# Two fused transformer layers: zero rows behind each expert's last row, at a place read from a register, instead of a fill of all regions

## The chip, the cores and the metric

The kernel runs on one core of a Trainium2 chip, as one program. The metric is device microseconds of one execution. A profiled execution is the same program with the hardware profiler on; its span is from the first to the last instruction, and its own time is the span and what lies around it.

## The reference, cut to what matters

Two layers, each a gated cross attention and a gated mixture of experts, on 16 sequences of 128 rows with 128 features (2048 rows). `_sigmoid`, masks and setup are left out.

```python
x = x + tanh(g_xattn[0]) * xattn0(layernorm(x), ctx)      # 16 heads of 8
x = x + tanh(g_ffn[0])   * ffn0(layernorm(x))             # one shared + 8 routed experts, top 2
x = x + tanh(g_xattn[1]) * xattn1(layernorm(x), ctx)      # 16 heads of 64, causal
x = x + tanh(g_ffn[1])   * ffn1(layernorm(x))             # 8 experts, top 2

def ffn1(x, gate_w, gate_b, w1, b1, w2, b2):
    scores = softmax(x @ gate_w.T + gate_b)
    topk_scores, topk_idx = top_k(scores, 2)
    w = one-hot of topk_idx, weighted with topk_scores    # (rows, 8)
    out = zeros
    for i in range(8):                                    # a later expert overwrites an earlier one
        h = relu((x * w[:, i:i+1]) @ w1[i].T + b1[i])
        y = h @ w2[i].T + b2[i]
        out = where(w[:, i:i+1] > 0, y, out)
    return out
```

Since a later expert overwrites, each row of `ffn1` needs only the larger-numbered of its two experts: 2048 rows in all, spread unevenly over 8 experts.

## The kernel before

All is float32, apart from small counts in bfloat16. Three phases follow each other, with a barrier of all engines between them, which opens when every engine has issued its last instruction: `first_attention_phase` (`att`), `first_experts_phase` (`ffn`) and `second_layer_phase` (`lay`), which holds the second attention and the second experts. Each engine's order is written out by hand, and engines wait for each other through semaphores.

**First attention.** It runs over 16 batches in pairs (`PAIRS` is 8; the middle six are a hardware loop). For each batch PE projects the keys (L227, from `ctxT`), turns the normalized rows (L214), projects queries (L219) and values (L235), makes four groups of scores (L244), turns four groups of probabilities (L253) and multiplies with the values (L264). ACT takes the exponentials (L373), POOL scales by the sum (L446), DVE finds lows, copies and inverts.

SP's program there is one list. In the loop of the pairs it loads the context of the pair's two batches into two buffers (L197), each as soon as the values of the batch two before it are made (`v_made`), and behind the second it issues `experts_share(i)`: one expert's weights for the first experts (L185, L186), five tiles of row numbers for their slots (L188), and a fill of 17 tiles of the second layer's slots with zeros (L191). After the loop come the share of expert 0, the rest of the padding (L201), ten small loads for the second routing (L203) and the eight loads of the second attention (L205: weights, all contexts, masks; the last is `kept_bo`). The first experts' phase starts PE with keys and values of the second attention (L1568, L1571), behind `att1_in`, which counts those eight.

**Second experts.** `slots[1]` in DRAM has a region of `REGION` tiles of 128 rows for each expert; a row is 257 numbers (128 weighted inputs, the row's number, 128 values of the residual). Routing gives each row a slot, `run` holds the next free slot of each expert, and POOL writes the rows there with indirect DMAs (L1116, `scatter`). DVE then makes a plan of 23 tiles (L1406 to L1417: `expert` and `place` of each tile). SP reads `place` into a register for each tile (L716) and loads the tile (L721), the first after `scattered` has counted all 16 scatters. A tile's unused rows must be zero, since a zero row number sends their results to a place that nothing reads, and tiles beyond the last come from the 8 tiles behind the regions. The fills of L191 write these zeros over all 136 tiles; POOL waits for them (`zeros_in_slots`, L1151) before it scatters.

Of the kernel before, what the change touches and what calls it, by code (L numbers as in the profile page):

```python
# [16 lines left out]
I32 = mybir.dt.int32  # L17
# [4 lines left out]
B, S, D = 16, 128, 128  # L22
# [6 lines left out]
E = 8  # L29
# [7 lines left out]
GROUPS = 4  # L37
# [3 lines left out]

ROWS = (D + 2, 2 * D + 1)

REGION = B * S // 128
NO_ROW = 65536.0

NTILES = [(uses * B * S + E * 127) // 128 for uses in (2, 1)]
# [26 lines left out]
def rows(ap, m):  # L74

    return ap.unsqueeze(1).to_broadcast([ap.shape[0], m, ap.shape[1]])
# [26 lines left out]
def first_attention_phase(nc, k, w):  # L103
# [3 lines left out]
    with ExitStack() as ctx:  # L107
        t = Tools(nc, ctx, 'att0', k.used)
# [42 lines left out]
        zero_row_set = t.sem('zero_row_set')  # L151
# [19 lines left out]
        @block.sync  # L171
        def _(sp):
            sp.dma_start(k.x[:, 0:GB, :], w['xr'][:, 0:GB, :]).then_inc(x_in[0], 16)
            sp.dma_start(k.wk0[:, :], w['wk0']).then_inc(keys_in, 16)
            sp.dma_start(k.bqkv0[:, :], w['bqkv0']).then_inc(keys_in, 16)
            sp.dma_start(k.wq0[:, :], w['wq0']).then_inc(queries_in, 16)
            sp.dma_start(k.wv0[:, :], w['wv0']).then_inc(queries_in, 16)
            for g in range(1, GROUPS):
                sp.dma_start(k.x[:, GB * g:GB * g + GB, :], w['xr'][:, GB * g:GB * g + GB, :]).then_inc(x_in[g], 16)
            sp.dma_start(k.wo0[:, :, :], w['wo0']).then_inc(outputs_in, 16)  # L180
            sp.dma_start(k.bo0[:, :], w['bo0'].partition_broadcast(128)).then_inc(outputs_in, 16)
            pads = NTILES[0] // E

            def experts_share(e):
                sp.dma_start(k.wup[:, e, :], w['up0'][:, e]).then_inc(k.w_in[0], 16)  # L185
                sp.dma_start(k.wdn[:, e, :, :], w['down0'][:, e]).then_inc(k.w_in[0], 16)  # L186
                tiles = slice(pads * e, pads * e + pads) if isinstance(e, int) else bass.ds(pads * e, pads)
                sp.dma_start(k.slots[0].bitcast(I32)[tiles], w['padding0'][tiles]).then_inc(k.slots_set, 16)  # L188
                n = REGION + 1
                part = slice(n * e, n * e + n) if isinstance(e, int) else bass.ds(n * e, n)  # L190
                sp.dma_start(k.slots[1][part].rearrange('t s c -> s t c'), rows(k.zero_row[:, :], n)).then_inc(k.zeros_in_slots, 16)  # L191
            sp.wait_ge(zero_row_set, 1)
            with sp.Fori(1, PAIRS) as i:
                for par in range(2):
                    b, _p = batch(i, par)
                    sp.wait_ge(v_made, b - 1)
                    sp.dma_start(ctxT[par][:, :], w['ctxT'][b]).then_inc(ctx_in[par], 16)  # L197
                experts_share(i)
            experts_share(0)
            rest = slice(pads * E, NTILES[0])  # L200
            sp.dma_start(k.slots[0].bitcast(I32)[rest], w['padding0'][rest]).then_inc(k.slots_set, 16)  # L201
            for dst, src in [(k.router[:, :], w['router1']), (k.gate_b[:, :], w['gate_b4']), (k.iota8[:, :], w['iota8'].partition_broadcast(128)), (k.iota8_next[:, :], w['iota8_next'].partition_broadcast(128)), (k.region[:, :], w['region'].partition_broadcast(128)), (k.ids[:, :], w['idf']), (k.dump[:, :], w['dump']), (k.iota_tile[:, :], w['iota_tile'][0:NTILES[1]].partition_broadcast(128)), (k.edges[:, :], w['edges'].partition_broadcast(128)), (k.upto[:, :, :], w['upto'].partition_broadcast(128))]:
                sp.dma_start(dst, src).then_inc(k.route_in, 16)  # L203
            for dst, src in [(k.wk1[:, :], w['wk1']), (k.wv1[:, :], w['wv1']), (k.ctxT[:, :, :], w['ctxT'].rearrange('b d s -> d b s')), (k.causal[:, :], w['causal']), (k.hidden[:, :, :], w['mask'].partition_broadcast(128)), (k.wq1[:, :], w['wq1']), (k.wo1[:, :, :], w['wo1']), (k.bo1[:, :], w['bo1'].partition_broadcast(128))]:
                sp.dma_start(dst, src).then_inc(k.att1_in, 16)  # L205
# [401 lines left out]
def second_layer_phase(nc, k, w):  # L607
# [8 lines left out]
    OPS = 23  # L616
    tg = k.tg[:, 3:4]
    slots_dram, out_dram = k.slots[1], k.outs[1]

    with ExitStack() as ctx:  # L620
        t = Tools(nc, ctx, "lay1", k.used)
# [18 lines left out]
        slot = t.sb("slot", [128, B], I32)  # L640
        ones_row = t.sb("ones_row", [1, 128])
        run = t.sb("run", [128, E])
        counts, tiles, spare, ends = (t.sb(n, [128, E]) for n in ("counts", "tiles", "spare", "ends"))
        over, upto_tiles = t.sb("over", [128, E, B]), t.sb("upto_tiles", [128, E, E])
        past, past_spare = t.sb("past", [128, NT, E]), t.sb("past_spare", [128, NT, E])
# [31 lines left out]
        routed, e_ready, rank_made, rank_ready = t.sem("routed"), t.sem("e_ready"), t.sem("rank_made"), t.sem("rank_ready")  # L677
        weighted, tails_ready, route_set, scattered = (t.sem(n) for n in ("weighted", "tails_ready", "route_set", "scattered"))
        plan_own, plan_ready = t.sem("plan_own"), t.sem("plan_ready")
        tile_in, tile_out = [t.sem(f"tile_in{i}") for i in range(R)], [t.sem(f"tile_out{i}") for i in range(R)]  # L680
        xt_made, xt_ready, upb_ready, upw_ready, up_made, hT_ready, down_made, yb_ready, put_ready = (
            t.sem(n) for n in ("xt_made", "xt_ready", "upb_ready", "upw_ready", "up_made", "hT_ready", "down_made", "yb_ready", "put_ready"))
# [12 lines left out]

        first_kv_banks = [sc_ps[0][0], sc_ps[0][1], sc_ps[1][0], sc_ps[1][1]]

        @block.sync
        def _(sp):
            for g in range(1, GROUPS):  # L700
                load_outputs(sp, k, g)
            for b in range(KVB, B):
                q, n = b % KVB, KV_ORDER.index(b)
                sp.wait_ge(k.kv_stored[n % 2], 16 * (n // 2 + 1))
                sp.wait_ge(o_made, 2 * (b - KVB) + 2)
                sp.dma_start(k.kv_sb[q][:, :], k.kv[b]).then_inc(kv_in[q], 16)
                e = b - KVB
                if e < E:
                    sp.dma_start(k.wup[:, e, :], w["up1"][:, e]).then_inc(k.w_in[1], 16)
                    sp.dma_start(k.wdn[:, e, :, :], w["down1"][:, e]).then_inc(k.w_in[1], 16)  # L710
            sp.dma_start(k.b1[:, :, :], w["b1"]).then_inc(k.bias_in, 16)
            sp.dma_start(k.b2[:, :, :], w["b2"].partition_broadcast(128)).then_inc(k.bias_in, 16)

            sp.wait_ge(plan_ready, 2)
            for tile in range(NT):
                at = sp.value_load(place[0:1, tile:tile + 1], min_val=0, max_val=E * REGION + E - 1)  # L716
                if tile == 0:
                    sp.wait_ge(scattered, 16 * B)
                if tile >= R:
                    sp.wait_ge(tile_out[tile % R], 16 * (tile // R))  # L720
                sp.dma_start(xin[tile % R], slots_dram[at]).then_inc(tile_in[tile % R], 16)  # L721
            for r in range(R):
                sp.wait_ge(tile_out[r], 16 * len(range(r, NT, R)))
# [202 lines left out]
        def _(act):  # L926
# [72 lines left out]
            def weigh(b):  # L999
                act.wait_ge(routed, OPS * (b // GB) + 18)  # L1000
                nc.scalar.activation(k.rowbuf[:, b, 0:D], k.rowbuf[:, b, 0:D], ACT.Copy,
                                     scale=weight[:, b:b + 1]).then_inc(weighted, 1)
# [68 lines left out]
            route_exponentials(g)  # L1071
            for s in range(GB):
                weigh(GB * g + s)

            def take_x(tile):
                act.wait_ge(xt_made, tile + 1)
# [25 lines left out]
        def _(pool):  # L1102
# [32 lines left out]
            def step(b):  # L1135
                for g in range(U):
                    if b + 1 < B:
                        shift(b + 1, g)
                    if g == 0:
                        normalize(b, U - 1)  # L1140
                    elif b + 1 < B:
                        normalize(b + 1, g - 1)
                if b < 2:
                    deviations(b + 2)
                    add_base(b + 2)
                g, stage = b // GB - 1, b % GB
                if b == 2:
                    pool.wait_ge(z_added, GROUPS)
                    pool.wait_ge(k.route_in, 16 * 10)
                    nc.gpsimd.tensor_copy(k.rowbuf[:, :, D], k.ids[:, :]).then_inc(route_set, 1)  # L1150
                    pool.wait_ge(k.zeros_in_slots, 16 * E)  # L1151
                    pool.wait_ge(route_set, 4)
                if stage == 0 and g >= 0:
                    deviations(GROUPS + g)
                if stage < 2 and g >= 1:
                    for s in range(2 * stage, 2 * stage + 2):
                        scatter(GB * (g - 1) + s)
# [36 lines left out]
        def _(dve):  # L1194
# [50 lines left out]
            V = nc.vector  # L1245
# [156 lines left out]
                ins.then_inc(plan_own, 1)  # L1402
                dve.wait_ge(plan_own, made[0])

            dve.wait_ge(routed, OPS * GROUPS)
            plan(V.tensor_tensor(counts[:, :], run[:, :], k.region[:, :], ALU.subtract))  # L1406
            plan(V.tensor_tensor(over[:, :, :], wide(counts[:, :], B), rows(k.edges[:, :], E), ALU.is_gt))
            plan(V.tensor_reduce(tiles[:, :], over[:, :, :], AX, ALU.add))
# [574 lines left out]
```

## Time and profile before

| | |
|---|---|
| time before, median of 3 runs | 679.13 us (674.47 to 680.45) |
| own time of the profiled execution | 672.14 us |
| its span | 670.3 us |
| granted TensorE clock, mean | 0.912 of 2.4 GHz |
| PE busy | 565.2 us (84%) |
| DVE, ACT, POOL busy | 386.7, 369.5, 357.7 us |
| bytes moved by DMA | 78.14 MB, of which the eight fills are 17.9 MB |

The first attention takes the span's first 184 us, the first experts' phase up to about 355, the second attention up to about 585, and the second routing and experts the rest. Busy shares are means over stages with different limits; what bounds a stage is read from the waits and the timeline of that stage. All times in the rows are microseconds from the span's start, unless marked ns.

### The profile page before, as it was taken

Reading aid. Unit: us, or ns where it says so; the run is one execution under the profiler, and the core shown is the slowest. Engines: PE = TensorE matmul, PEld = TensorE weight load, DVE = VectorE, ACT = ScalarE, POOL = GpSimd, SP = SyncE. Lnnn points to the kernel's source line nnn. Section 1 sums busy time; section 2 is a strip of 40 time slices with the busy share of each in tenths; the row PEclk is TensorE's granted clock in tenths of the full one; section 3 lists DMA queues with packets and bytes.
Section 4 is the critical chain, followed back from the end, with each engine's and each line's share of the span. In section 5 each row is a group of like instructions: output and inputs, shape, how many; then the busy total and the mean of one; then the engine's idle time right before and its main releaser. Section 6 shows DMA issues by size and latency. Waiting matters only on the chain. (4 is left out here: it accounts for less than half of the span.)

```text
span 670.3 us, 14908 instructions
## 1 busy us (share of the span) xinstructions
PE 565.2 (84%) x4549; PEld 456.0 (68%) x4550; DVE 386.7 (58%) x1058; ACT 369.5 (55%) x1164; POOL 357.7 (53%) x363
## 2 busy tenths in 40 slices
PE   5688898889379999899997598999798798735996
PEld 3455565555265877899995487989688697624995
DVE  5566766668327310234323679897976987641664
ACT  4777877779035266334335456675456655521663
POOL 4854555455022772254554679884576668331444
PEclk9898988889679999899999799998898988955999
DMA  3156654559951178322214022533322310012231
GB/s 98 44 147 190 188 148 129 146 143 274 259 183 68 52 287 326 136 76 72 63 53 127 0 96 96 189 112 141 127 79 79 118 48 28 1 38 88 77 96 41
DMA packets 51610, 78.14 MB, mean 117 GB/s; under 512 B 7538, under 2 KB 40178, under 8 KB 48338
## 3 DMA queue, kind: packets, MB, share of 16 engines
q1 hardware_dynamic: 45186, 56.33, 28.2%
q10 hardware_dynamic: 2592, 12.78, 4.8%
q0 software_dynamic: 3776, 8.31, 3.7%
q8 instruction: 31, 0.51, 0.3%
q14 instruction: 25, 0.20, 0.1%
HBM read 38.63 MB, written 41.37 MB: 119 GB/s over the span
## 5 line engine op out<-in xcount | busy, mean ns | idle before, releaser
L446 POOL TENSOR_TENSOR att_probs<-att_probs,att_inv 128x512 f32<-128x512 f32 x64 | 66.4, 1039 | 64.4 <-DVE att_inv L517 64.3
L373 ACT ACTIVATE att_probs<-att_sc_ps,att_low 128x128 f32<-128x128 f32 x256 | 89.9, 379 | 2.5 <-DVE att_low L497 2.1
L1128 POOL TENSOR_TENSOR lay_probs<-lay_probs,lay_low 128x512 f32<-128x512 f32 x64 | 66.5, 1040 | 29.1 <-DVE lay_low L1221 28.6
L1133 POOL TENSOR_TENSOR lay_probs<-lay_probs,lay_inv 128x512 f32<-128x512 f32 x64 | 67.5, 1054 | 24.9 <-DVE lay_inv L1228 24.6
L244 PE MATMUL att_sc_ps<-att_kT,att_qT 128*128 128x512 f32 x128 | 75.6, 681 | 2.1 <-issue 1.2
L1763 POOL DMA_INDIRECT outs<-ffn_y,ffn_xin x39 | 37.6, 965 | 56.3 <-DVE ffn_y L1848 53.0
L1226 DVE TENSOR_REDUCE lay_total<-lay_probs 128x4 f32<-128x512 f32 x64 | 43.5, 680 | 31.8 <-ACT lay_probs L958 31.2
L1688 ACT ACTIVATE kept_kv<-ffn_bank 128x512 f32<-128x512 f32 x56 | 32.8, 597 | 49.8 <-PE ffn_bank L1568 36.6
L253 PEld LDWEIGHTS att_t_ps<-kept_ident,att_probs 128*128 128x128 f32 x256 | 32.4, 150 | 37.6 <-issue 27.5
L512 DVE COPY att_pT<-att_t_ps 128x512 f32<-128x512 f32 x64 | 43.8, 684 | 23.2 <-PE att_t_ps L253 23.1
L497 DVE TENSOR_REDUCE att_low<-att_sc_ps 128x4 f32<-128x512 f32 x64 | 44.2, 691 | 22.3 <-PE att_sc_ps L244 20.1
L970 ACT ACTIVATE lay_pT<-lay_t_ps 128x512 f32<-128x512 f32 x64 | 37.9, 592 | 34.4 <-PE lay_t_ps L779 34.4
L373 ACT ACTIVATION_READ_ACCUMULATOR att_probs<-att_sc_ps,att_low 128x1 f32 x256 | 56.1, 219 | 0.0
L779 PE MATMUL lay_t_ps<-kept_ident,lay_probs 128*128 128x128 f32 x256 | 43.4, 295 | 14.6 <-ACT lay_pT L970 11.0
L958 ACT ACTIVATE lay_probs<-lay_probs 128x512 f32<-128x512 f32 x64 | 40.0, 626 | 27.7 <-POOL lay_probs L1128 27.7
L1848 DVE TENSOR_SCALAR ffn_y<-ffn_bank,ffn_xin 128x128 f32<-128x128 f32 x39 | 13.7, 351 | 64.3 <-PE ffn_bank L1655 64.3
L1757 POOL DMA_INDIRECT slots<-ffn_rowbuf,ffn_slot x32 | 33.1, 1034 | 32.4 <-DVE ffn_slot L1815 23.0
L253 PE MATMUL att_t_ps<-kept_ident,att_probs 128*128 128x128 f32 x256 | 41.9, 289 | 6.7 <-POOL att_probs L446 4.2
L1218 DVE SCALAR_TENSOR_TENSOR lay_probs<-lay_sc_ps,kept_bias 128x512 f32<-128x512 f32 x64 | 43.4, 678 | 5.1 <-PE lay_sc_ps L768 5.1
L1221 DVE TENSOR_REDUCE lay_low<-lay_probs 128x4 f32<-128x512 f32 x64 | 43.9, 686 | 2.2
L779 PEld LDWEIGHTS lay_t_ps<-kept_ident,lay_probs 128*128 128x128 f32 x256 | 29.6, 148 | 22.2 <-issue 13.9
L1646 PE MATMUL ffn_bank<-ffn_xt,ffn_upw 128*128 128x128 f32 x312 | 42.6, 281 | 0.7 <-ACT ffn_xt L1719 0.7
(276 smaller groups left out, 1329.5 us busy)
## 6 DMA issues: line engine op xcount, KB each, us to landing
slots<-kept_zero_row SPq DMA_DIRECT2D x8, 2184.5 KB, 11.3
kv<-kept_kv ACTq DMA_DIRECT2D x12, 1024.0 KB
kept_kv<-kv SPq DMA_DIRECT2D x12, 1024.0 KB, 4.8
kept_wup<-in_up SPq DMA_DIRECT2D x16, 256.0 KB, 5.2
kept_wdn<-in_down SPq DMA_DIRECT2D x16, 256.0 KB, 5.3
kept_kv<-slots SPq DMA_DIRECT2D x23, 128.5 KB, 2.1
ffn_xin<-slots SPq DMA_DIRECT2D x39, 65.0 KB, 1.9
slots<-in_padding SPq DMA_DIRECT2D x8, 260.0 KB, 4.2
```

What stands on the lines that cost most here:

```text
L244: nc.tensor.matmul(sc_ps[g % SB][:, :, :].rearrange('p a b -> p (a b)'), qT[q][:, g, :], kT[q][:, :, :].rearrange('p a b -> p (a b)'), sta ...
L253: mm = nc.tensor.transpose(t_ps[g % TB][:, hh, :], probs[U * q + g][:, hh, :], k.ident[:, :])
L373: last = nc.scalar.activation(p[:, hh, :], src[:, hh, :], ACT.Exp, bias=low[U * q + g][:, hh:hh + 1], scale=-1.0, accum_out=total[U * q + ...
L446: nc.gpsimd.tensor_tensor(p, p, wide(inv[U * q + g][:, :], S), ALU.mult).then_inc(probs_ready, 1)
L497: nc.vector.tensor_reduce(low[U * q + g][:, :], sc_ps[g % SB][:, :, :], AX, ALU.min).then_inc(low_ready, 1)
L512: nc.vector.tensor_copy(pT[U * q + g][:, :, :], t_ps[g % TB][:, :, :]).then_inc(pT_ready, 1)
L779: mm = nc.tensor.transpose(t_ps[:, c, :], probs[U * (b % 2) + g][:, c, :], k.ident[:, :])
L1128: nc.gpsimd.tensor_tensor(p, p, wide(low[U * (b % 2) + g][:, :], S), ALU.subtract).then_inc(shifted, 1)
L1133: nc.gpsimd.tensor_tensor(p, p, wide(inv[U * (b % 2) + g][:, :], S), ALU.mult).then_inc(probs_ready, 1)
L1218: nc.vector.scalar_tensor_tensor(out=p, in0=sc_ps[half][r][:, :, :], scalar=-scale, in1=rows(k.bias[:, b, :], G), op0=ALU.mult, op1=ALU.ad ...
L1221: nc.vector.tensor_reduce(low[n][:, :], p, AX, ALU.min).then_inc(low_ready, 1)
L1226: nc.vector.tensor_reduce(total[n][:, :], probs[n][:, :, :], AX, ALU.add).then_inc(total_ready, 1)
```

## The change

The fills of all regions in the first attention go. What must be zero is now written in three places: behind the loop of the first attention SP zeroes only the 8 tiles behind the regions; after the second routing, when DVE knows where each expert's rows end, SP and ACT write 128 zero rows from there on, for the even and the odd experts (`put_pad`), with the row read from a register; and the first tile load waits for all of these. A region grows from 16 to 17 tiles, so that 128 rows behind a full one stay inside. POOL's wait for the fills goes.

```diff
-REGION = B * S // 128
+REGION = B * S // 128 + 1
@@ first attention, SP
-                n = REGION + 1
-                part = slice(n * e, n * e + n) if isinstance(e, int) else bass.ds(n * e, n)
-                sp.dma_start(k.slots[1][part].rearrange('t s c -> s t c'), rows(k.zero_row[:, :], n)).then_inc(k.zeros_in_slots, 16)
-            sp.wait_ge(zero_row_set, 1)
             with sp.Fori(1, PAIRS) as i:
...
             experts_share(0)
+            sp.wait_ge(zero_row_set, 1)
+            sp.dma_start(k.slots[1][E * REGION:].rearrange('t s c -> s t c'), rows(k.zero_row[:, :], E)).then_inc(k.zeros_in_slots, 16)
@@ second layer
+        def put_pad(queue, e):
+
+            if e < 2:
+                queue.wait_ge(pads_known, 1)
+            at = queue.value_load(pad_at[0:1, e:e + 1], min_val=0, max_val=128 * (REGION * E - 1))
+            queue.dma_start(slots_dram.rearrange("t s c -> (t s) c")[bass.ds(at, 128), :], k.zero_row[:, :]).then_inc(pads_set, 16)
@@ SP
+            for e in range(0, E, 2):
+                put_pad(sp, e)
             sp.wait_ge(plan_ready, 2)
             for tile in range(NT):
                 at = sp.value_load(place[0:1, tile:tile + 1], min_val=0, max_val=E * REGION + E - 1)
                 if tile == 0:
+                    sp.wait_ge(k.zeros_in_slots, 16)
+                    sp.wait_ge(pads_set, 16 * E)
                     sp.wait_ge(scattered, 16 * B)
@@ ACT, behind the last weigh
+            for e in range(1, E, 2):
+                put_pad(act, e)
@@ POOL, batch 2
-                    pool.wait_ge(k.zeros_in_slots, 16 * E)
@@ DVE
-            dve.wait_ge(routed, OPS * GROUPS)
+            dve.wait_ge(routed, OPS * GROUPS - 1)
+            V.tensor_copy(pad_at[:, :], run[:, :]).then_inc(pads_known, 1)
```

SP in the pairs' loop of the first attention and behind it, before (`att_ctxT` is a batch's context, `kept_wup` and `kept_wdn` an expert's weights):

```order
L197 DMA att_ctxT<-in_ctxT 128x128
L185 ISA
L185 DMA kept_wup<-in_up 128x512
L186 REGISTER_ALU
L186 DMA kept_wdn<-in_down 128x512
L188 ISA
L188 DMA slots<-in_padding 16x4160
L191 ISA
L191 DMA slots<-kept_zero_row 128x17x257
L193 REGISTER_ALU
L193 COMPARE_AND_BRANCH
```

The same place with the change, up to the first rows behind the loop:

```order
L188 DMA slots<-in_padding 16x4160
L189 REGISTER_ALU
L189 COMPARE_AND_BRANCH
L185 DMA kept_wup<-in_up 128x512
L186 DMA kept_wdn<-in_down 128x512
L188 DMA slots<-in_padding 16x4160
L197 DMA slots<-kept_zero_row 128x8x257 [waits att0_zero_row_set]
L199 DMA slots<-in_padding 16x7280
```

A share now ends with its padding, and one write of 8 tiles stands behind the last share, ahead of the rest of the padding.

SP between the second attention's loads and the first tiles, before (`lay_place` is the plan, `kept_kv<-slots` a tile's load):

```order
L712 DMA kept_b<-in_b 128x1024
L716 TENSOR_LOAD lay_place [waits lay1_plan_ready]
L716 ISA x2
L721 ISA [waits lay1_scattered]
L721 DMA kept_kv<-slots 128x257
```

And with the change, where the first two of SP's four pads are shown, and then the last:

```order
L719 DMA kept_b<-in_b 128x1024
L702 TENSOR_LOAD lay_pad_at [waits lay1_pads_known]
L702 ISA x2
L703 ISA
L703 DMA slots<-kept_zero_row 128x257
L702 TENSOR_LOAD lay_pad_at
...
L703 DMA slots<-kept_zero_row 128x257
L725 TENSOR_LOAD lay_place [waits lay1_plan_ready]
L725 ISA x2
L732 ISA [waits lay1_scattered,lay1_pads_set,kept_zeros_in_slots]
L732 DMA kept_kv<-slots 128x257
```

Four register reads and four writes now stand ahead of the plan's first read, and the first tile's load waits for three semaphores where it waited for one. ACT has four like these between its last weighting of rows and its first turned tile.

## Rows read from the trace of the kernel before

**Rows 1.** Waits in 0 to 190: us in total, times, longest us
```profile
PE att_q_ps L227 <- DMA att_ctxT<-in_ctxT: 14.0, 6, 2.9
```
**Rows 2.** PE timeline, L227: start us, us, operation, idle before and its releaser
```profile
34.30 0.39 PE L227 MATMUL att_q_ps<-att_ctxT,kept_wk 128*128 128x128 f32 x2
...
44.70 0.49 PE L227 MATMUL att_q_ps<-att_ctxT,kept_wk 128*128 128x128 f32 x2 [2.39 <-DMA att_ctxT<-in_ctxT]
...
64.16 0.80 PE L227 MATMUL att_q_ps<-att_ctxT,kept_wk 128*128 128x128 f32 x2 [2.94 <-DMA att_ctxT<-in_ctxT]
73.45 0.38 PE L227 MATMUL att_q_ps<-att_ctxT,kept_wk 128*128 128x128 f32 x2
84.49 0.80 PE L227 MATMUL att_q_ps<-att_ctxT,kept_wk 128*128 128x128 f32 x2 [2.65 <-DMA att_ctxT<-in_ctxT]
...
153.91 0.39 PE L227 MATMUL att_q_ps<-att_ctxT,kept_wk 128*128 128x128 f32 x2
```
**Rows 3.** SP timeline; the last line is of all 14 ctxT issues (ns min/median/max)
```profile
71.94 0.58 SPq L188 DMA_DIRECT2D slots<-in_padding  x1
72.72 0.42 SPq L191 DMA_DIRECT2D slots<-kept_zero_row  x1
78.51 12.51 SPq L197 DMA_DIRECT2D att_ctxT<-in_ctxT  x2
...
182.75 0.43 SPq L205 DMA_DIRECT2D kept_bo<-in_bo  x1
...
L197 SPq DMA_DIRECT2D att_ctxT<-in_ctxT x14: 332/346/356, 10.6 to 150.7; - x14
```
**Rows 4.** DMA issues in 70 to 84.6: count, KB each, median us to landing
```profile
slots<-kept_zero_row SPq DMA_DIRECT2D x1, 2184.5 KB, 11.5
slots<-in_padding SPq DMA_DIRECT2D x1, 260.0 KB, 4.2
```
**Rows 5.** Stretches: us, busy of PE, PEld, DVE, ACT, POOL, clock, DMA share, GB/s
```profile
51.87:60.10 8.23, 8.11 (x69) 5.07 (x66) 6.27 (x17) 7.66 (x39) 5.16 (x6) 1.00 0.95 280
...
32.32:40.17 7.85, 7.85 (x67) 5.06 (x66) 6.16 (x16) 6.41 (x31) 4.51 (x5) 1.00 1.02 295
...
61.20:64.20 3.00, 0.06 (x2) 0.04 (x1) 0.84 (x2) 0.66 (x4) 1.04 (x1) 0.91 0.43 106
64.20:66.00 1.80, 1.80 (x8) 1.80 (x9) 0.15 (x1) 0.37 (x1) 0.00 (x0) 0.50 0.00 0
```
**Rows 6.** DVE and PE timelines where the next phase starts
```profile
183.64 0.18 DVE L83 TENSOR_TENSOR kept_mean<-kept_stats 128x16 f32<-128x16 f32 x1 [7.06 <-PEq L107]
...
185.75 4.22 DVE L1773 TENSOR_SCALAR ffn_rowbuf<-kept_x,kept_mean,kept_rstd 128x128 f32<-128x128 f32 x16 [1.15 <-POOL kept_rstd L100]
...
189.14 3.78 PE L1568 MATMUL ffn_bank<-kept_ctxT,kept_wk 128*128 128x128 f32 x16 [13.29 <-DMA kept_bo<-in_bo]
```
**Rows 7.** Stretches at that phase's end, columns as in rows 5
```profile
150.50:176.50 26.00, 21.96 (x209) 13.89 (x209) 18.32 (x48) 16.23 (x86) 11.39 (x11) 0.93 1.01 257
...
176.00:178.00 2.00, 0.00 (x0) 0.00 (x0) 0.54 (x2) 0.00 (x0) 0.00 (x0) 0.50 0.63 79
...
178.00:188.00 10.00, 0.00 (x0) 0.00 (x0) 3.15 (x16) 0.00 (x0) 3.33 (x4) 0.50 1.02 342
```
**Rows 8.** Timeline at the second routing's end; the third line is of the chain
```profile
599.77 1.28 ACT L1001 ACTIVATE kept_wide_rows<-kept_wide_rows,lay_weight 128x128 f32<-128x128 f32 x4 [3.17 <-DVE lay_weight L1297]
600.51 0.17 DVE L1310 CAST lay_slot<-lay_top 128x4 int32<-128x4 f32 x1
605.28 2.69 DMA slots<-kept_wide_rows,lay_slot
608.15 3.66 SPq L721 DMA_DIRECT2D kept_kv<-slots  x4
```
**Rows 9.** SP's reads of a register (ns), and the stretch of the last scatters
```profile
L716 SPq TENSOR_LOAD <-lay_place x23: 262/271/611, 604.1 to 652.0; - x23
...
603.00:608.00 5.00, 0.00 (x0) 0.00 (x0) 3.11 (x13) 0.00 (x0) 2.67 (x3) 0.50 0.30 105
```

More of the change, by code:

```diff
@@ L642, in second_layer_phase @@
         run = t.sb("run", [128, E])
+        pad_at = t.sb("pad_at", [128, E], I32)
         counts, tiles, spare, ends = (t.sb(n, [128, E]) for n in ("counts", "tiles", "spare", "ends"))
@@ L679, in second_layer_phase @@
         plan_own, plan_ready = t.sem("plan_own"), t.sem("plan_ready")
+        pads_known, pads_set = t.sem("pads_known"), t.sem("pads_set")
         tile_in, tile_out = [t.sem(f"tile_in{i}") for i in range(R)], [t.sem(f"tile_out{i}") for i in range(R)]
```

## The prediction

> **What bounds the kernel now.** I read the waits of the first 190 us, then the PE, SP and DVE timelines there, the table of stretches, the DMA issues, and last the stretch where the second layer's routing hands over to its experts.
>
> The first attention is what the fill touches. PE waits six times, 14.0 us in all, for a 64 KB load of ctxT at L227 [rows 1]. The timeline shows which: every second batch from 44.70 on stalls, and the batch between runs through (that of 73.45, for one) [rows 2]. SP's timeline shows why. Behind every second ctxT load SP issues an expert's weights, its padding (71.94) and a fill (72.72, 2.24 MB); the next ctxT load goes out at 78.51 on the same queue [rows 3]. The fill lands 11.5 us after its issue, at 84.2, and PE goes on at 84.49 [rows 2, 4]. So a ctxT load lands when the fill ahead of it has.
>
> A stall costs more than its idle time. In 61.20 to 64.20 PE does next to nothing, and in 64.20 to 66.00 the granted clock is 0.50 (1.2 GHz) [rows 5]. Without a stall near it one batch takes 8.23 us at clock 1.00 with PE busy 8.11 of it [rows 5].
>
> The end of the phase is held by the same queue. DVE's first operation of the next phase starts at 183.64, after 7.06 us without work (its last ended at 176.58), because the barrier also waits for SP, whose last load goes out at 182.75 [rows 3, 6]. Then PE waits until 189.14 for the last of the eight loads of the second attention's weights (bo1) [rows 6].
>
> **What goes.** Eight fills of 17 tiles (17.9 MB).
>
> Term 1, the stalls. From L227 of batch 3 (34.30) to L227 of batch 15 (153.91) are 119.61 us for 12 batches [rows 2]. PE is dense up to the first stall: its instruction before that ends at 44.70 - 2.39 = 42.31. So I set the first interval to 8.0 and the other eleven to 8.23: 98.5. Gain 21.1 us. Bounds: 7.85 a batch, as in 32.32 to 40.17, while ACT still had slack (6.41 busy, later 7.66 of 8.23) [rows 5], gives 25.4; 8.5, should ACT be a little slower over many batches, gives 17.6. I take 8.23 since ACT and PE are both nearly full there.
>
> Do the remaining loads stall ctxT? The padding, last of a share, lands at 71.94 + 4.2 = 76.1, and the next ctxT goes out at 78.51, one unstalled batch (8.23) after the one at 70.28 that the share follows [rows 3, 4]. So a share is in 5.9 us after its ctxT went out, with 2.4 us of room: no.
>
> Term 2, the phase's end. Compute ends 21.1 us earlier, at 155.5. The barrier opened 0.46 us after SP's last issue (182.75 + 0.43 to 183.64) [rows 3, 6], so it can open at 156.0. But the loads must be there as well. SP's last ctxT goes out at 150.7 [rows 3], now 129.6. Behind it (bytes by the loads' shapes): the first share lands after 5.9 (135.5); the second, 0.79 MB at 257 GB/s, 3.1; the new 8-tile zero write of 1.05 MB at the fill's 276 GB/s (2.24 MB from 76.1 to 84.2) 3.8; the rest of the padding and ten small loads, some 0.67 MB at 257, 2.6; the second attention's 3.54 MB at the 342 GB/s of 178 to 188, 10.4: 155.4 [rows 4, 7]. The small loads run slower than that mean (79 GB/s in 176 to 178) [rows 7], so I add 2.2: 157.6. PE then starts at 157.7 instead of 189.14: **31.4 us** for both terms. Bounds: with 7.85 a batch SP issues 4.2 us earlier too, 35.7; with 8.5 (compute ends at 159.0), and with loads 5 us later than I have them as well, 28 and 23.
>
> Behind 189.14 everything waits on PE or on loads issued after the barrier, so it shifts as it is. DVE's normalized rows end at 189.97, 6.3 us after the barrier [rows 6], or 162.3 now; PE has the keys and values of one batch to make from 157.7 before it turns the first rows, and takes the last of them after three more groups. The clock is no gain: it was 0.50 at 176 to 188 [rows 7], and PE again starts after a thin end of phase.
>
> **What moves.** zero_row_set is waited for later on SP, long after POOL's memset: nothing. POOL no longer waits for zeros_in_slots in batch 2 of the second layer; the fills landed in the first phase: nothing.
>
> **What is added**, at the second layer's routing. DVE converts run to pad_at between the slots' conversion (600.51) and L1406; that is one more 128x8 operation of 0.17 us like its neighbour [rows 8], but L1406 no longer waits for the slots' conversion, so about 0.1 us, and the plan that DVE makes next is not what tile 0 waits for. SP and ACT each read four registers and issue four writes of 132 KB. SP's nearest sequence is its tile loads, also with an address from a register: four in 3.66 us, so 1.11 apart [rows 8]. Starting at about 600.85, SP's fourth pad goes out at about 605.0; ACT, free at 601.05 [rows 8], at 605.3. With the 2.69 us of the last scatter, which writes as many bytes to the same tensor [rows 8], they are in at 607.7 and 608.0.
>
> What hides them is POOL's scatters: the last goes out at 605.28 and lands at 607.97, and the first tile load starts at 608.15 [rows 8]. So the new wait ahead of it ends within 0.3 us of the old one; I add 0.3. The pads have no other cover: if they land later, tile 0 is late by as much, and PE with it, since its weights are fetched before. Bounds: 0, or the padding's 4.2 us to landing [rows 4], 609.5, so 1.5.
>
> Reading a register takes SP 0.27 us [rows 9]. The Trainium skill ("DMA: Bandwidth & Descriptors", Latency and other measured facts) gives a floor of about 600 ns for a tensor_load. By it, as an estimate, four reads would put the last pad 1.3 us later and the cost at 1.3 instead of 0.3; the trace's 0.27 decides, since it is the same sequence on the same engine.
>
> Sum in the profiled execution: 672.14 - 31.4 + 0.3 = 641.0 (1.84 of that lies around its span). The three runs shown lie 2.3 to 8.3 us above that execution, their median 7.0; the four together average 676.6. I add 5: **646 us**.
>
> **Rivals.**
>
> 1. ACT or POOL takes the pace over once ctxT is in time. For it: a batch behind a stall takes 9.3 (64.16 to 73.45), not 8.23 [rows 2], and ACT is busy 7.66 of 8.23 [rows 5]. Against it: that batch holds the stretch at clock 0.50, and in the one without it the engines are busy less than PE, POOL 5.16 [rows 5]. At 9.4 a batch only 6.8 is gained, compute ends at 169.8 with the loads long in, PE starts at 170.4, gain 18.7: 653.7 in that execution, 659 here.
>
> 2. The queue stays the bound at the end: the loads land at 165 rather than 157.6, as if the two shares and the rest ran at half the rate I gave them. Gain 24: 654 here. For it: 79 GB/s at 176 [rows 7].
>
> 3. The pads delay the scatters. Both write to the same tensor at the same time; the DMA engines' share is 0.30 in 603 to 608 [rows 9], which speaks against it. If all 1.05 MB went ahead of the last scatter at 276 GB/s, tile 0 is late by 3.8 us: 650. The Trainium skill (same page, Issuing engines are not separate DMA queues) says that transfers issued from several engines run on the same DMA engines and interleave, and that spreading them saves issue time alone. By that rule the split over SP and ACT buys no bandwidth, and the estimate is this rival's.
>
> 4. Slower: the register-addressed writes take as long as a fill did, one after the other on their queue. Place: the four pads of SP and ACT before tile 0; price 4 x 11.5 = 46 us from 601.4 against the scatters' 607.97, so 39 late, and 672.14 - 31.4 + 39 = 680, 685 here. It decides from about 9.5 us a pad. Against it: a pad holds a 17th of the bytes, and loads with a register's address go out 1.11 apart [rows 8].
>
> That the fill was hidden anyway is excluded for the stalls by the landing times, as far as a trace can.
>
> **How the numbers follow.** Forecast 0.66, rival 1 0.16, rival 2 0.08, rival 3 0.06, rival 4 0.04. Low end: 35.7 gained, on the runs' lowest offset 2.3: 638.7, say 637. High end: to rival 1, 660. That leaves out rival 4 and the outer halves of rival 1 and of the offset. About 1% (6.8 us) is what a measurement of this kernel can tell from no change. Forecast and rivals 1 to 3 are faster by more: 0.95 with a part of rival 1 that ends shorter; same 0.03; slower 0.02, rival 4 shared between these two.
>
> **What would show it.** Right: no PE wait for ctxT at the line of L227; L227 to L227 8.0 to 8.4 us twelve times with clock 1.00; the next phase's first matmul at 156 to 160; the first tile load of the second layer's experts within 0.5 us of the last scatter's landing. Wrong: intervals of 9 us or more with waits on ACT or POOL (rival 1); PE idle over 5 us before the first matmul of that phase (rival 2); tile 0 released by a pad or by a scatter that lands over 3 us after its issue (rivals 3, 4).

## The result and the profile after

The changed kernel takes 641.25 us (median of 4 runs, 640.13 to 644.32), the kernel before 676.8 us beside it (672.15 to 680.45): ratio 0.9485, 95% interval 0.9411 to 0.956. The forecast was 646 us, 637 to 660. The profiled execution's own time is 640.13 us against 672.14, and DMA moves 62.35 MB against 78.14.

The waits of PE in 0 to 190 us (us in total, times, longest). No ctxT wait is left, where [rows 1] had 14.0 us; of the second attention's loads, 4.8 us remain:

```profile
PE ffn_bank L1581 <- DMA kept_bo<-in_bo: 4.8, 1, 4.8
```

The PE timeline (start, us): the key projection of batches 3, 4 and 15 (before [rows 2], the line is now L225), the next phase's first matmul [rows 6], the second attention's first, and the first tile of the second experts:

```profile
34.75 0.39 PE L225 MATMUL att_q_ps<-att_ctxT,kept_wk 128*128 128x128 f32 x2
42.60 0.38 PE L225 MATMUL att_q_ps<-att_ctxT,kept_wk 128*128 128x128 f32 x2
...
133.65 0.38 PE L225 MATMUL att_q_ps<-att_ctxT,kept_wk 128*128 128x128 f32 x2
159.37 3.78 PE L1581 MATMUL ffn_bank<-kept_ctxT,kept_wk 128*128 128x128 f32 x16 [4.82 <-DMA kept_bo<-in_bo]
326.59 0.57 PE L746 MATMUL lay_sc_ps<-kept_ctxT,kept_wk 128*128 128x128 f32 x3 [1.45 <-PEq L1471]
580.12 0.45 PE L901 MATMUL lay_t_ps<-kept_ident,kept_kv 128*128 128x128 f32 x1 [15.54 <-DMA kept_kv<-slots]
```

The last two of these in the PE timeline of the kernel before:

```profile
356.68 0.57 PE L735 MATMUL lay_sc_ps<-kept_ctxT,kept_wk 128*128 128x128 f32 x3 [1.45 <-PEq L1458]
610.33 0.45 PE L890 MATMUL lay_t_ps<-kept_ident,kept_kv 128*128 128x128 f32 x1 [10.89 <-DMA kept_kv<-slots]
```

DVE's timeline of the changed kernel where the barrier opens, and SP's list ahead of it [rows 3, 6]:

```profile
154.97 0.29 DVE L535 BATCH_NORM_STATS2 kept_stats<-kept_x 128x6 f32<-128x128 f32 x1
155.79 0.18 DVE L83 TENSOR_TENSOR kept_mean<-kept_stats 128x16 f32<-128x16 f32 x1 [0.53 <-PEq L107]
```
```profile
143.21 1.82 SPq L203 DMA_DIRECT2D kept_ctxT<-in_ctxT  x1
145.07 6.30 SPq L203 DMA_DIRECT2D kept_causal<-in_causal  x1
...
152.84 0.43 SPq L203 DMA_DIRECT2D kept_bo<-in_bo  x1
```

Last the second routing's end [rows 8]. The chain has the last scatter and the first tile's load; SP's timeline has its four pads; the DMA issues of 566 to 580 give KB each and the median us to landing; the stretches end with clock, DMA share and GB/s:

```profile
570.43 7.31 DMA slots<-kept_wide_rows,lay_slot
577.95 2.04 DMA kept_kv<-slots
```
```profile
566.94 3.78 SPq L703 DMA_DIRECT2D slots<-kept_zero_row  x4
```
```profile
slots<-kept_zero_row ACTq DMA_DIRECT2D x4, 128.5 KB, 4.3
slots<-kept_zero_row SPq DMA_DIRECT2D x4, 128.5 KB, 5.1
...
slots<-kept_wide_rows,lay_slot POOLq DMA_INDIRECT x4, 5.9
```
```profile
569.00:571.00 2.00, 0.00 (x0) 0.00 (x0) 0.73 (x3) 0.00 (x0) 1.53 (x2) 0.50 1.08 237
571.00:573.00 2.00, 0.00 (x0) 0.00 (x0) 0.67 (x3) 0.00 (x0) 0.56 (x1) 0.50 1.18 186
573.00:575.00 2.00, 0.00 (x0) 0.00 (x0) 1.00 (x4) 0.00 (x0) 0.00 (x0) 0.50 0.86 167
575.00:577.00 2.00, 0.00 (x0) 0.00 (x0) 0.00 (x0) 0.00 (x0) 0.00 (x0) 0.50 0.01 2
```

SP's reads of `pad_at` (ns min/median/max) answer to [rows 9]:

```profile
L702 SPq TENSOR_LOAD <-lay_pad_at x4: 275/328/492, 565.9 to 569.6; - x4
```

The pads now fill the DMA engines at the moment the last scatters go out, and the last scatter lands after 7.31 us, not 2.69. By the two profiled executions:

| step | before | after | difference |
|---|---|---|---|
| start of the first experts' phase on PE | 189.14 | 159.37 | -29.8 |
| from there to the second attention | 167.5 | 167.2 | -0.3 |
| second attention and routing, up to the last scatter | 248.6 | 243.8 | -4.8 |
| last scatter's issue to PE's first tile | 5.05 | 9.69 | +4.6 |
| that tile to the end of the span | 60.0 | 58.2 | -1.8 |

The change explains the first and the fourth line. The third and the fifth hold nothing that it touches; the first experiment asks whether they repeat.

### The profile page after: what moved, and what is told of

Its sections match the earlier page's. It is cut to its first block and busy times, and to the rows that moved or that the text cites. A ratio compares the mean times of both kernels' runs of the same rounds, so it can differ in the third digit from the quotient of the medians.

```text
span 638.3 us, 14939 instructions
## 1 busy us (share of the span) xinstructions
PE 549.6 (86%) x4549; PEld 443.1 (69%) x4550; DVE 383.7 (60%) x1059; ACT 369.9 (58%) x1164; POOL 358.1 (56%) x363
## 2 busy tenths in 40 slices
DMA packets 36267, 62.35 MB, mean 98 GB/s; under 512 B 7554, under 2 KB 24834, under 8 KB 32994
## 5 line engine op out<-in xcount | busy, mean ns | idle before, releaser
L242 PE MATMUL att_sc_ps<-att_kT,att_qT 128*128 128x512 f32 x128 | 71.6, 647 | 2.0 <-issue 1.2
L251 PEld LDWEIGHTS att_t_ps<-kept_ident,att_probs 128*128 128x128 f32 x256 | 30.1, 142 | 36.3 <-issue 25.3
L251 PE MATMUL att_t_ps<-kept_ident,att_probs 128*128 128x128 f32 x256 | 39.5, 277 | 7.3 <-POOL att_probs L444 4.7
L1201 POOL DMA_INDIRECT out<-kept_kv,lay_put_row x23 | 22.0, 958 | 41.2 <-DVE kept_kv L1453 41.2
```

What stands on the lines that cost most here:

```text
L242: nc.tensor.matmul(sc_ps[g % SB][:, :, :].rearrange('p a b -> p (a b)'), qT[q][:, g, :], kT[q][:, :, :].rearrange('p a b -> p (a b)'), sta ...
L251: mm = nc.tensor.transpose(t_ps[g % TB][:, hh, :], probs[U * q + g][:, hh, :], k.ident[:, :])
```

## Experiments

The letters of theories in the expectations hold within one group: the first four runs, and the others.

**The changed kernel once more**, without an edit.

> The changed kernel once more, unchanged, for the terms of the sum. Theory A (the pads cost about 4.6 us and two stretches were shorter by chance of the clock): the tail repeats, with the last scatter landing about 7.3 us after its start and tile 0's load going out behind it, while the second attention (326.59 to 570.43 = 243.8 us in the first trace) comes out anywhere between 243 and 249. Theory B (the change also makes the second attention 4.8 us shorter): it is 243 to 245 again. Time 640 to 644.

641.18 us (639.68 to 644.79; the kernel before took 675.3 beside the first four runs, ratio 0.9487, 0.9445 to 0.9529). The last scatter lands after 7.00 us, so the tail repeats. The second attention, from its first matmul to the last scatter (328.13 to 574.71), takes 246.6 us, where the other execution had 243.8; over all profiles here, with and without fill or pads, it lies between 243.8 and 248.6. In the five runs below that keep the fills in the first attention it takes 243.8 to 245.0 us. Its -4.8 is thus not the change's: the one execution of before stood at the upper end.

**Pads and fills together**: do the pads cost in the tail whatever the first attention does? The fills now hold 18 tiles each, as the regions have grown.

```diff
@@ changed kernel: experts_share
+                n = REGION + 1
+                sp.dma_start(k.slots[1][part]..., rows(k.zero_row[:, :], n)).then_inc(k.zeros_in_slots, 16)
@@ put_pad
+                queue.wait_ge(k.zeros_in_slots, 16 * E)
```

> The fills stay where they were (18 tiles each, since a region has 17), and the pads are added at the second routing. Theory A (pads share the DMA engines with the last scatters): the stalls of the first attention are back, the last scatter lands 7 us or more after its start instead of 2.69, and the time is 4 to 6 us above the kernel before, about 681. Theory C (the pads are hidden, as forecast, and the scatter was late for another reason that the fill's absence brings): landing 2.7 to 3.0 and the time of the kernel before within 2 us.

686.53 us (ratio 1.0166, 1.0124 to 1.0207). The waits, and the chain at the tail:

```profile
PE att_q_ps L227 <- DMA att_ctxT<-in_ctxT: 22.8, 6, 4.5
```
```profile
616.06 7.09 DMA slots<-kept_wide_rows,lay_slot
623.38 2.00 DMA kept_kv<-slots
625.51 0.46 PE lay_t_ps L903
```

From the last scatter to PE's first tile are 9.45 us: 4.4 more than before, with the fills there. The larger fill takes the rest of the 11 us: the waits for ctxT are 22.8 us where [rows 1] has 14.0, and twelve batches take 132.4 us where [rows 2] have 119.6. (That is more than the rest; the second attention came out 4.8 us shorter in this execution.) The pads by themselves cost time; the gain is all from taking the fills away.

**Fill on ACT's queue**: is it the place behind the fill on SP's queue that makes ctxT late?

```diff
@@ kernel before: SP's fill goes, no pads
+            def fill(e):
+                act.dma_start(k.slots[1][part]..., rows(k.zero_row[:, :], n)).then_inc(k.zeros_in_slots, 16)
@@ ACT, pair, in the second group of scores of the odd batch
+                                    fill(i + 1)
```

> The fills stay in the first attention and nothing is added later, but ACT issues them, on its own DMA queue, one per pair (two in the first pair). Theory A, queue order (ctxT waited because it stood behind the fill on SP's queue): PE waits for ctxT less than 3 us in all, intervals of L225's projection are 8.2 to 8.6 us, and with no pads the tail is that of before, so 634 to 640 us: faster than the changed kernel by 2 to 6. Theory D, shared engines (ctxT waited because the fill's bytes keep the DMA engines busy): ctxT lands late again, waits of 1 to 3 us on every batch, and 655 to 675.

668.71 us (ratio 0.9896, 0.9866 to 0.9925). The stalls stay (waits; then ACT's fill, SP's next ctxT and PE's start on it, from the timelines; then the DMA issues of 80 to 92, last column us to landing):

```profile
PE att_q_ps L223 <- DMA att_ctxT<-in_ctxT: 20.6, 7, 4.7
```
```profile
80.68 0.40 ACTq L375 DMA_DIRECT2D slots<-kept_zero_row  x1
```
```profile
85.17 12.34 SPq L193 DMA_DIRECT2D att_ctxT<-in_ctxT  x2
```
```profile
91.02 0.49 PE L223 MATMUL att_q_ps<-att_ctxT,kept_wk 128*128 128x128 f32 x2 [2.52 <-DMA att_ctxT<-in_ctxT]
```
```profile
slots<-kept_zero_row ACTq DMA_DIRECT2D x1, 2184.5 KB, 10.1
att_ctxT<-in_ctxT SPq DMA_DIRECT2D x1, 64.0 KB, 5.8
```

The fill lands at 90.8, the ctxT load behind it on the other queue at 91.0. The table of DMA queues, by stretch (85.0 to 86.5, then 88.0 to 89.5), shows ACT's queue (q10) alone at first, and SP's (q1) only when the fill runs out:

```profile
q10 hardware_dynamic: 430, 0.44, 108.1%
```
```profile
q10 hardware_dynamic: 321, 0.32, 85.0%
q1 hardware_dynamic: 89, 0.04, 9.8%
```

So the load waits for something that both queues share, and not for its place on its own queue. The Trainium skill ("DMA: Bandwidth & Descriptors", Issuing engines are not separate DMA queues) says that transfers of several issuing engines run on the same DMA engines; these rows agree. The same page of the Trainium skill (Queues, rings and completion order) says that a DMA engine turns between queues packet by packet. By that rule, had the load's packets been in their queue, it would have moved bytes from soon after 85.17; here none moved before 88.5, and the measurement decides. The load took 5.8 us, where an undisturbed one takes 1.7 (below). Whether the engines held its packets back or had not been handed them yet, the trace does not show.

**The second attention's loads first**: what does the order of SP's list cost behind the loop? The eight loads go ahead of the 8-tile zero write, the rest of the padding and the ten small loads.

```diff
@@ changed kernel: SP, behind the loop
             experts_share(0)
+            for dst, src in [(k.wk1[:, :], w['wk1']), ..., (k.bo1[:, :], ...)]:
+                sp.dma_start(dst, src).then_inc(k.att1_in, 16)
             sp.wait_ge(zero_row_set, 1)
```

> The changed kernel with the eight loads of the second attention ahead of the 8-tile zero write, the rest of the padding and the ten small loads on SP's list. If these set PE's start in the next phase (159.37, after 4.82 us of waiting for the last load), it starts at 156 to 157 and the time falls by 2 to 3.5 us, to about 638. If the loads themselves are what takes so long, nothing changes.

637.58 us (ratio 0.9433, 0.9389 to 0.9476), some 3.6 less than the changed kernel. The intervals of the two ratios overlap, so the start of PE is the better evidence: it starts with the barrier:

```profile
156.17 3.76 PE L1581 MATMUL ffn_bank<-kept_ctxT,kept_wk 128*128 128x128 f32 x16 [1.25 <-PEq L107]
```

The loads' lateness in the changed kernel is thus worth 159.37 - 156.17 = 3.2 us.

**Fill split**: do the bytes cost, or the length of one write? Before, with 13 of the 17 tiles behind the pair's first ctxT and 4 behind the share; no pads. (Before in the next four runs: 674.66.)

```diff
@@ kernel before: SP
             experts_share(e): ...
+                fill(e, 13, 4)
             with sp.Fori(1, PAIRS) as i: ...
+                    if par == 0:
+                        fill(i, 0, 13)
+            fill(0, 0, 13)
             experts_share(0)
```

> The kernel before with each fill cut in two: 13 tiles go out behind the pair's first ctxT, 4 tiles behind the share, and no zero rows from a register. Theory A (a ctxT load is late only because a fill that is unfinished when it goes out takes 11.5 us, more than one batch): each piece is in within some 9 us and 3 us, so the stalls shrink to below 5 us in all, twelve batches take 98 to 103 us, the phase's queue ends later by the last fill, and the tail is as before (last scatter 2.7 to 3.0 us to landing): 640 to 650 us. Theory B (the bytes as such, 17.9 MB more on the shared DMA engines within the phase, make the loads late wherever they stand): PE still waits 12 us or more for ctxT, 112 us or more for twelve batches: 660 to 675 us.

643.17 us (ratio 0.952, 0.9463 to 0.9576). All 17.9 MB are written in the first attention, and no wait for ctxT is left: twelve batches take 98.8 us. SP's timeline, and the DMA issues of 71 to 90:

```profile
72.43 0.41 SPq L187 DMA_DIRECT2D slots<-kept_zero_row  x1
80.17 0.35 SPq L200 DMA_DIRECT2D att_ctxT<-in_ctxT  x1
```
```profile
slots<-kept_zero_row SPq DMA_DIRECT2D x2, 1670.5 KB, 8.3
...
att_ctxT<-in_ctxT SPq DMA_DIRECT2D x3, 64.0 KB, 1.7
```

A piece issued at 72.43 needs 8.3 us, about one batch, and the next ctxT, at 80.17, lands in 1.7 us. Theory A holds: the price was lateness, not bytes. What this version still loses goes at the phase's end, where expert 0's whole fill of 17 tiles stands ahead of the second attention's loads (PE timeline):

```profile
164.10 1.22 PE L1574 MATMUL ffn_bank<-kept_ctxT,kept_wk 128*128 128x128 f32 x4 [9.14 <-DMA kept_bo<-in_bo]
```

**Pads of 16 long rows, and pads of half the bytes**: what in the pads delays the last scatter? The first writes each expert's zeros as 16 rows of 8 KB; POOL zeroes a buffer for them, 1.80 us at 556.71, which does not hold up the last four scatters (they wait for ACT until 570.38). The second (on pads and fills together) writes 129 of the 257 columns; the fill supplies the rest.

```diff
@@ changed kernel, 16 long rows
-            queue.dma_start(slots_dram...[bass.ds(at, 128), :], k.zero_row[:, :])
+            queue.dma_start(slots_dram...[bass.ds(at, 128), :].rearrange("(a b) c -> a (b c)", b=8), zeros[:, :])
@@ pads and fills together, half the bytes
+            queue.dma_start(slots_dram...[bass.ds(at, 128), 0:D + 1], k.zero_row[:, 0:D + 1])
```

> The changed kernel with each expert's 128 zero rows written as 16 rows of 8 KB instead of 128 rows of 1 KB: the same bytes to the same place, an eighth of the rows. Theory C (the late landing of the last scatter comes from the number of rows or packets in flight beside it): last scatter lands in 3 to 5 us instead of 7.0 to 7.3, and the time falls by 2 to 4 us against the changed kernel, to 637 to 639 us. Theory D (the bytes do it: 1.05 MB of zero rows share the DMA engines with the last scatters): landing stays at 6.5 to 7.5 us and the time within 1 us of the changed kernel's 641.

> The run with fills and zero rows both, with the zero rows cut to 129 of their 257 columns (the fill supplies the rest): half the bytes in the same number of rows and of DMAs. Theory C (the number of rows counts): the last scatter lands in about 7 us as with full rows (7.09). Theory D (bytes count): 4.5 to 5.5 us, and PE's first tile follows the last scatter's issue by 7 to 8 us instead of 9.7.

Half the bytes: the last scatter lands after 5.18 us, and PE's first tile follows its issue by 7.67 us (chain):

```profile
614.91 5.18 DMA slots<-kept_wide_rows,lay_slot
620.33 2.11 DMA kept_kv<-slots
622.58 0.46 PE lay_t_ps L903
```

Without pads that stretch is 5.05 to 5.49 us in five profiles, with full pads 9.45 to 9.69 in four. Half the bytes in as many rows and DMAs thus cost about half of the 4.3. The stretches split that cost in two. The last bytes move until 607.4 in the kernel before, until 575.5 in the changed kernel with its full pads, and until 617.7 with half of the bytes: 2.1, 5.1 and 2.8 us after the last scatter's issue. This part shrinks with the bytes. From there to the scatter's landing are 0.6, 2.2 and 2.4 us, and this second part does not. The number of rows and of DMAs, the same in both pad runs, is not excluded as its cause; it stays open. A single execution, at 682.69 us, decides nothing about the time.

The long rows miss both expectations: 647.11 us (ratio 0.9582, 0.9531 to 0.9633), slower than the changed kernel. The chain ends on a pad, and SP's reads of the register, 328 ns in the median before the edit, wait (ns min/median/max):

```profile
577.39 6.42 DMA slots<-lay_zeros
```
```profile
L704 SPq TENSOR_LOAD <-lay_pad_at x4: 279/1102/2224, 569.7 to 574.7; - x4
```
```profile
573.00:575.00 2.00, 0.00 (x0) 0.00 (x0) 0.56 (x2) 0.00 (x0) 1.70 (x2) 0.50 0.85 111
575.00:577.00 2.00, 0.00 (x0) 0.00 (x0) 0.00 (x0) 0.00 (x0) 0.14 (x1) 0.50 0.84 88
```

The engines are about as busy as in the changed kernel but move 111 and 88 GB/s here, where the changed kernel has 186 and 167 in two stretches behind its last scatter's issue. Over six such stretches, from 571 to 583, the long rows have 88 to 138 GB/s in five and 224 in one. Why the long rows move slower stays open.

**Fill later**: the kernel before with the fills moved into the second attention, and its eight loads first; no pads.

```diff
@@ kernel before: SP's fill in the first attention goes; SP, second layer
+            for e in range(4):
+                fill(e)
             for b in range(KVB, B): ...
+                if e < 4:
+                    fill(4 + e)
@@ POOL, scatter
+                if b == 0:
+                    pool.wait_ge(k.zeros_in_slots, 16 * E)
```

> The kernel before with the fills taken out of the first attention and issued by SP in the second attention (experts 0 to 3 at its start, 4 to 7 behind the key and value loads of batches 4 to 7), waited for by POOL at its first scatter, and with the second attention's eight loads ahead of the small ones; no zero rows from a register. Theory E (the fill costs only where a load that PE needs within one batch stands beside it; the second attention has no such load): first attention as in the changed kernel (12 batches in 99 us), PE starts the second phase at 156 to 158, last scatter lands in 2.7 to 3.0 us, 632 to 635 us, faster than both kernels. Rival F (the second attention's keys and values or weights come late beside a fill): PE waits of 3 us or more on kept_ctxT or kept_kv loads in 160 to 400 us, 638 us or more.

633.55 us (631.1 to 638.24; ratio 0.9388, 0.9326 to 0.945), the lowest median here. The fills land 19.8 us after their issue in the median, nobody waits for them, and PE waits for no DMA from 156 to 400; PE starts the second phase at once (PE timeline), and the tail is as before (chain):

```profile
156.93 3.33 PE L1574 MATMUL ffn_bank<-kept_ctxT,kept_wk 128*128 128x128 f32 x14 [1.25 <-PEq L107]
```
```profile
571.04 3.04 DMA slots<-kept_wide_rows,lay_slot
574.25 2.14 DMA kept_kv<-slots
```

**All pads from SP**: does the second queue buy anything?

```diff
@@ changed kernel: SP; ACT's put_pad goes
-            for e in range(0, E, 2):
+            for e in range(E):
                 put_pad(sp, e)
```

> The changed kernel with all eight zero-row writes issued by SP, none by ACT. Theory D (the bytes on the shared DMA engines set the landing; the split over two queues buys nothing but issue time): SP's last write goes out some 3.9 us later, at about 574.5 on the changed kernel's times, just ahead of the last bytes at 575, and tile 0 starts within 1.5 us of the changed kernel's: PE's first tile 9 to 11.5 us after the last scatter goes out, time within 2 us of 641. Rival G (issue and one queue count): the first tile starts 3 us or more later than in the changed kernel, 644 us or more.

642.07 us (ratio 0.9533, 0.948 to 0.9585; before 673.29 in the last two runs). From the last scatter (POOL, 571.34) to PE's first tile (581.57) are 10.2 us, against 9.45 to 9.69. Now the last pad ends the wait, short to land but late to go out (chain):

```profile
576.29 2.87 DMA slots<-kept_zero_row
579.35 2.09 DMA kept_kv<-slots
```

SP issues its last pad at 576.29, where the changed kernel's four are out by 566.94 + 3.78 = 570.72 (the two timelines stand 0.9 us apart). The second queue thus saves some 5 us of issue, and half a microsecond or a little more to the first tile.

**Split fill with the loads first**: the split fills, and the eight loads ahead of the last large piece.

```diff
@@ split fill: SP, behind the loop
-            fill(0, 0, 13)
             experts_share(0)
+            (the eight loads of the second attention)
+            fill(0, 0, 13)
```

> The kernel with split fills, with the second attention's eight loads put ahead of the last expert's large fill piece, the rest of the padding and the small loads; no zero rows from a register. Theory A (the fill costs only through loads that wait beside or behind it): twelve batches in 98 to 100 us, PE starts the second phase at 156 to 158 with no wait of 2 us on those loads, last scatter lands in 2.7 to 3.0 us: 632 to 636 us, level with the version that fills in the second attention, with all 17.9 MB still written in the first. Theory B (the bytes cost wherever they stand): PE starts after 160 or the second attention is longer than 249 us: 640 us or more.

636.7 us (ratio 0.9442, 0.9393 to 0.9492). No ctxT wait, and the tail is as before: 2.77 us to landing. PE starts at 159.70, later than expected, though the loads are there: the barrier waits for SP, whose small loads now go out behind the last fill, until 159.25 (PE and SP timelines):

```profile
159.70 3.75 PE L1574 MATMUL ffn_bank<-kept_ctxT,kept_wk 128*128 128x128 f32 x16 [5.38 <-PEq L107]
```
```profile
158.52 0.73 SPq L211 DMA_DIRECT2D kept_upto<-in_upto  x1
```

PE's start is 2.8 us behind that of the version that fills later, about the 3.2 us that lie between their times. The 636.7 lies just above theory A's 632 to 636 and below theory B's 640: the missed start is the barrier's, not the bytes'.

## Why the prediction was right, and where not

- **Stalls, term 1: right.** 34.75 to 133.65 are 98.90 us for twelve batches, predicted 98.5, at clock 1.00, with no wait for ctxT. ACT and POOL did not take the pace over (PE is busy 97.07 of the 98.90): rival 1 is out.
- **"Lands when the fill ahead of it has": right; "on the same queue" is no part of the cause.** The fill on ACT's queue stalled PE no less (20.6 us). The split fill shows the condition: what is in flight must be in within about one batch.
- **Phase's end, term 2: 1.6 us short.** The barrier came as predicted (155.79 for 156.0). The loads were "157.6"; the last went out at 152.84 and landed 6.5 us later, at 159.3. The term that was too small is the second attention's 3.54 MB, put at 10.4 us and 342 GB/s: the engines moved 272 GB/s from 146.0 to 159.2, 13.2 us. Why they were slower is not shown. SP was held up for 6.30 us at one issue, but in the kernel before it was held up for 5.04 us at the same one, and the engines moved 342 GB/s there [rows 7]. 29.8 us were gained of 31.4.
- **The tail: wrong, +4.6 us for "+0.3".** The step that failed is "What hides them is POOL's scatters": the scatters don't hide the pads, they share the DMA engines with them. The pads' 2.69 us to landing was read from a scatter with the engines at share 0.30 [rows 8, 9]; the pads raise that share to 1.08 and 1.18 themselves, and even the stated bound of 1.5 was too low. Rival 3 named the mechanism, gave 3.8 us (1.05 MB at 276 GB/s) and had 0.06; its argument against, the share of 0.30 before, describes the stretch without the pads. That 3.8 comes near 4.6 is partly luck: the last bytes move 3.0 us later than before, and 1.6 us more pass between them and the landing, which no term has and no run explains. A scatter that lands over 3 us after its issue was the prediction's own sign of being wrong here. On the split over two queues the runs have 10.2 us to the first tile from one queue, and 9.45 to 9.69 from two. By the rule cited there, from the Trainium skill ("DMA: Bandwidth & Descriptors", Issuing engines are not separate DMA queues), a second queue saves issue time alone; these runs agree.
- **The register reads: right.** They took 328 ns in the median, near the 271 of [rows 9]; only beside the long rows was it 1.1 us. The Trainium skill ("DMA: Bandwidth & Descriptors", Latency and other measured facts) gives a floor of about 600 ns for such a read; here it was less, and the measurement decides.
- **The sum: close partly by chance.** Tail and loads make 641.0 + 4.3 + 1.6 = 646.9 in that execution; it took 640.13, as the second attention and the last experts came out 6.6 us shorter, which the runs do not tie to the change: in the repeat they are 246.6 and 58.8 us, 3.1 us shorter than before. The 5 us added for the runs measured 1.1 (median of the four over the profiled execution's own time); for the kernel before they are 4.7. Two terms that were 5.9 us too cheap were thus covered by 6.6 us that no term foresaw.

## What to carry to other kernels

In this kernel a write of megabytes cost through the small load issued while it was unfinished, on either of two queues: cut such a write into pieces that are done within one period, or put it where no load is due within its length, before replacing it by a finer write on the critical tail. When a change adds transfers next to the last ones of a stage, price them by their bytes at the rate of a full stretch, and not by the landing time of one that had the engines nearly to itself; the landing can come later still, here 2.2 us after the last bytes where it had been 0.6. And loads that the next phase needs first belong first in the list, but a barrier that waits for the list's end still counts every issue behind them.

## What was not expected of the hardware

- A 64 KB load issued on SP's queue 4.5 us behind a 2.24 MB write on ACT's queue moved nothing for about 3 us and landed with it, 5.8 us after issue; alone 1.7 us.
- In the changed kernel the last bytes moved at about 575.5 us, yet the last scatter landed at 577.74 (570.43 + 7.31), 2.2 us later. In the kernel before it was 0.6 us, and with half of the pads' bytes still 2.4.
- Rows eight times as long, from 16 partitions, moved at 88 to 138 GB/s in five of six stretches with the DMA engines about as busy, and SP's register reads took up to 2.2 us beside them.
